# Attention's preparation in halves of eight heads, the second half inside the batch's own first main steps

**Trace summary.** How to read it: one execution, slowest core, us unless ns; L and a number is a source line. 1 busy time by engine, 2 the same in 40 slices (tenths; PEclk the granted TensorE clock), 3 DMA queues, 4 the chain that set the end, 5 groups by cost and what they waited for, 6 DMA issues and landing times. The chain is left out here.

```text
span 1987.3 us, 24859 instructions
## 1 busy us (share of the span) xinstructions
PE 1746.0 (88%) x8863; PEld 1110.2 (56%) x8883; DVE 1490.2 (75%) x2453; ACT 1317.4 (66%) x2110; POOL 634.4 (32%) x761
## 2 busy tenths in 40 slices
PE   8999788889988988999887887999787878888998
PEld 5888566667665655888433333787232333333786
DVE  6888677878787766888777773787788877773787
ACT  6999586667767778999546666555653445666554
POOL 1444210111111111444525433132698434423131
PEclk9999999999999998999899999999899898998999
DMA  3222000000000001221000000110355000000210
GB/s 105 76 70 67 20 19 1 19 20 19 1 19 19 11 11 43 76 69 64 17 1 1 1 1 1 60 59 1 115 166 174 1 1 1 1 1 1 75 43 22
DMA packets 35082, 73.14 MB, mean 37 GB/s; under 512 B 3600, under 2 KB 8080, under 8 KB 34960
## 3 DMA queue, kind: packets, MB, share of 16 engines
q1 hardware_dynamic: 34960, 71.56, 11.1%
HBM read 70.03 MB, written 1.51 MB: 36 GB/s over the span
## 5 line engine op out<-in xcount | busy, mean ns | idle before, releaser
L678 DVE TENSOR_TENSOR hid_lo<-arena,hid_hi 128x512 fp32r<-128x512 f32 x384 | 342.8, 905 | 70.4 <-ACT arena L624 69.0
L1771 DVE TENSOR_REDUCE arena<-ps 128x1 f32<-128x512 f32 (+3 forms) x352 | 215.5, 640 | 52.6 <-PE ps L1390 47.2
L1562 ACT ACTIVATE arena<-ps 128x1024 f32<-128x1024 f32 (+3 forms) x256 | 167.9, 703 | 105.6 <-PE ps L1405 105.0
L562 PE MATMUL ps<-x_hi,w_hi 128*128 128x512 f32 x512 | 209.1, 408 | 2.2 <-DVE arena L793 2.1
L563 PE MATMUL ps<-x_lo,w_hi 128*128 128x512 f32 x512 | 203.7, 398 | 0.0
L564 PE MATMUL ps<-x_hi,w_lo 128*128 128x512 f32 x512 | 203.5, 397 | 0.0
L621 ACT ACTIVATE hid_hi<-ps,wslot 128x512 fp32r<-128x512 f32 x256 | 177.4, 693 | 33.7 <-PE ps L564 6.3
L1677 POOL TENSOR_SCALAR_AFFINE_SELECT arena<-arena 128x256 f32<-128x256 f32 x256 | 110.3, 437 | 227.2 <-ACT arena L1562 224.4
L624 ACT ACTIVATE arena<-ps,wslot 128x512 f32<-128x512 f32 x256 | 175.1, 684 | 0.0
L1386 PE MATMUL ps<-arena 128*128 128x128 bf16 (+3 forms) x496 | 123.3, 307 | 40.5 <-DVE arena L1771 16.5
L645 POOL TENSOR_TENSOR x<-x,arena 128x512 f32<-128x512 f32 x64 | 108.5, 1699 | 147.0 <-DVE arena L636 147.0
(11 more groups left out here) (335 smaller groups left out, 4222.9 us busy)
## 6 DMA issues: line engine op xcount, KB each, us to landing
arena<-gates_dram SPq DMA_DIRECT2D x96, 256.0 KB, 3.5
arena<-bc_dram SPq DMA_DIRECT2D x79, 256.0 KB, 3.4
wslot<-pack_a SPq DMA_DIRECT2D x16, 514.5 KB, 3.5
wslot<-pack_b SPq DMA_DIRECT2D x8, 900.5 KB, 4.5
wslot<-pack_c SPq DMA_DIRECT2D x8, 768.0 KB, 4.1
res<-x_in SPq DMA_DIRECT2D x4, 256.0 KB, 4.9
out_dram<-res SPq DMA_DIRECT2D x4, 256.0 KB, 2.9
con<-consts_dram SPq DMA_DIRECT2D x1, 575.0 KB, 3.9
```

Of the source, the lines that this page charges most:

```text
L562: pe.matmul(ps[:, bank, :], w1, hi, start=start, stop=False)
L678: dve.tensor_tensor(hid_lo[item % 2][:, k, :], hid32[:, k, :], hid_hi[item % 2][:, k, :].bitcast(F32), ALU.subtract).then_inc(S["hid_ok"], 1)
L1562: act.activation(pt[:, u % NPT, :, 0:n], ps[:, 2 * r:2 * r + 2, 0:n], ACT.Exp, scale=SCALE).then_inc(S["exp_ok"], 1)
L1771: dve.tensor_reduce(neg_max[:, i, heads[0]:heads[-1] + 1:step], ps[:, bank, 0:len(heads) * keys].rearrange("p (m k) -> p m k", k=keys), AX ...
```

**Old kernel.**

| | us |
|---|---|
| median of 3 runs | 1999.74 (1995.7 to 1999.9) |
| profiled execution | 1989.07 |
| its span | 1987.3 |
| TensorE busy | 1746.0 (88%) |
| VectorE busy | 1490.2 (75%) |
| ScalarE busy | 1317.4 (66%) |
| GpSimd busy | 634.4 (32%) |
| maxima (L1771), 352 reductions | 215.5 busy |

**Reference program.**

```python
qkv = h @ attn_w
q, k, v = jnp.split(qkv, 3, axis=-1)        # reshaped to B, T, n_head, D: 4, 512, 16, 8
q = q * cos + _rotate_half(q) * sin
k = k * cos + _rotate_half(k) * sin
scores = jnp.einsum('bqhd,bkhd->bhqk', q, k) / jnp.sqrt(jnp.float32(D))
scores = jnp.where(causal, scores, jnp.float32(-1e+30))
p = jax.nn.softmax(scores, axis=-1)
y = jnp.einsum('bhqk,bkhd->bqhd', p, v).reshape(B, T, C)
```

**Change tried.** A batch's maxima and its second turning of the queries are cut into heads 0 to 7 and heads 8 to 15. The first half is prepared in the opening (batch 0) or inside the main steps of the batch before. The second half's maxima run in the batch's own main steps 0 to 5 and its turned queries in 1 to 6; the scores of step 8, issued during step 7, are the first that read them. The lead of two steps is gone, an opening has 11 steps instead of 16, the `again` copies of ScalarE are eight a batch, half as large, and the layer norms in batch 3 start at steps 7, 9 and 11 with shorter distances between their parts. The order of the uses of the two banks is now one list over all four batches.

```diff
+        HALF = {0: 2, 1: 4, 2: 8, 3: 8}
+
+        def max_uses(b, i, half, a=0, n=None):
+            first = HALF[i] * half
+            return [("max", b, i, u) for u in range(first + a, first + (HALF[i] if n is None else a + n))]
+
+        def opening_uses(b):
+            one = lambda kind, i: [(kind, b, i, 0)]
+            return [one("qkv", 0) + one("qkv", 1), one("qkv", 2), one("key", 0) + one("query", 0), max_uses(b, 0, 0),
+                    one("key", 1) + one("query", 1) + one("qkv", 3) + one("again", 0), max_uses(b, 1, 0),
+                    one("key", 2) + one("query", 2) + one("again", 1), max_uses(b, 2, 0, 0, 4),
+                    one("key", 3) + one("query", 3) + max_uses(b, 2, 0, 4, 4), one("again", 2) + max_uses(b, 3, 0),
+                    one("again", 3)]
+
+        def main_uses(b, j):
+            late = lambda i: [("again", b, i, 1)]
+            one = lambda kind, i: [(kind, b + 1, i, 0)]
+            mine = {0: max_uses(b, 0, 1), 1: late(0) + max_uses(b, 1, 1), 2: late(1) + max_uses(b, 2, 1, 0, 4),
+                    3: max_uses(b, 2, 1, 4, 4), 4: late(2) + max_uses(b, 3, 1, 0, 4), 5: max_uses(b, 3, 1, 4, 4),
+                    6: late(3)}.get(j, [])
+            if b + 1 == NB:
+                return mine
+            following = {0: one("qkv", 0) + one("qkv", 1), 4: one("key", 0) + one("query", 0),
+                         6: one("key", 1) + one("query", 1) + one("qkv", 2) + max_uses(b + 1, 0, 0),
+                         7: one("again", 0) + max_uses(b + 1, 1, 0),
+                         8: one("again", 1) + one("key", 2) + one("query", 2) + one("qkv", 3),
+                         9: max_uses(b + 1, 2, 0, 0, 4), 10: max_uses(b + 1, 2, 0, 4, 4),
+                         11: one("again", 2) + one("key", 3) + one("query", 3), 12: max_uses(b + 1, 3, 0, 0, 4),
+                         13: max_uses(b + 1, 3, 0, 4, 4), 14: one("again", 3)}.get(j, [])
+            return mine + following
+
+        SIDE_USES = [use for step in opening_uses(0) for use in step]
+        SIDE_USES += [use for b in range(NB) for j in range(4 * TPB) for use in main_uses(b, j)]
         USE_AT = {use: n for n, use in enumerate(SIDE_USES)}
-        USES_BY_STEP = [2, 3, 5, 9, 13, 18, 23, 26, 29, 36, 41, 44, 48, 53, 58, 60]
-        LEAD = 2
-
-        def ahead(b, j):
-
-            return [(b + 1 + (j + LEAD) // STEPS, (j + LEAD) % STEPS)] if b + 1 + (j + LEAD) // STEPS < NB else []
-
+        USES = len(SIDE_USES)
...
-        NORM_STEPS = [1, 3, 7]
+        NORM_STEPS = [7, 9, 11]
+        OPENING = 11
...
+            def freed(n):
+                for k in (n, n - 1):
+                    pe.wait_ge(S[f"side_free{k % 2}"], side_freed(c, k))
+
...
                     if kind == "again":
-                        pe.wait_ge(S["m_ok"], 4 * q + i + 1)
+                        pe.wait_ge(S["m_ok"], rows_made(q, i, u))
...
-                    for hp in range(PAIRS):
+                    for hp in range(PAIRS // 2 * u, PAIRS // 2 * (u + 1)) if kind == "again" else range(PAIRS):
...
-                if j == 0 and r == 0:
-                    for parity in range(2):
-                        pe.wait_ge(S[f"side_free{parity}"], USES * (q + 1) // 2)
+                if j % (2 * TPB) == 0 and r == 0:
+                    freed(USE_AT["again", b, TPB - 1, j // (2 * TPB)])
...
+            for step in opening_uses(0):
+                for use in step:
+                    side(use)
+                    if use == ("key", 0, 0, 0):
+                        pe.wait_ge(S["ln_xc"], 4 * c["ln"] + NB)
+                    if USE_AT[use] >= USE_AT["key", 0, 0, 0]:
+                        idle_products(pe, 2 + USE_AT[use] % 2, 1 if use[0] == "max" else 2)
             pe.wait_ge(S["ln_xc"], 4 * c["ln"] + NB)
             pe.wait_ge(S["ln_rs"], 4 * c["ln"] + NB)
             pe.wait_ge(S["dl_v"], 4 * c["attn"] + 2)
             for r in range(2):
                 scores(0, 0, r)
-            for j in range(1, LEAD):
-                side_step(1, j)
             for b in range(NB):
                 for j in range(STEPS):
                     def sides(quarter):
-                        for to, at in ahead(b, j):
-                            first = USES_BY_STEP[at - 1] if at else 0
-                            many = USES_BY_STEP[at] - first
-                            for n in range(many * quarter // 4, many * (quarter + 1) // 4):
-                                side(to, first + n)
+                        uses = main_uses(b, j)
+                        for use in uses[len(uses) * quarter // 4:len(uses) * (quarter + 1) // 4]:
+                            side(use)
...
-                    for at in ahead(b, j):
-                        side(*at)
+                    late_half(b, j)
+                    if b + 1 < NB:
+                        following(b + 1, j)
                     if b == LATE:
-                        if j - 2 in NORM_STEPS:
-                            act_norm_square(act, c, NORM_STEPS.index(j - 2))
+                        if j - 1 in NORM_STEPS:
+                            act_norm_square(act, c, NORM_STEPS.index(j - 1))
+                        if j - 3 in NORM_STEPS:
+                            act_norm_root(act, c, NORM_STEPS.index(j - 3))
                         if j - 4 in NORM_STEPS:
-                            act_norm_root(act, c, NORM_STEPS.index(j - 4))
-                        if j - 6 in NORM_STEPS:
-                            act_norm_high(act, c, NORM_STEPS.index(j - 6))
...
+            def max_rows(b, i, half):
+                n = USE_AT["max", b, i, HALF[i] * (half + 1) - 1]
+                heads = slice(8 * half, 8 * half + 8)
+                m1 = qk16[:, i, heads, QROWS:QROWS + 1]
+                m2 = qk16[:, i, heads, QROWS + 1:QROWS + 2]
+                for k in (n, n - 1):
+                    dve.wait_ge(S[f"side_free{k % 2}"], side_freed(c, k))
+                dve_done(dve, dve.tensor_copy(m1, neg_max[:, i, heads].unsqueeze(2)))
+                dve.tensor_tensor(m2, neg_max[:, i, heads].unsqueeze(2), m1, ALU.subtract).then_inc(S["m_ok"], 1)
+
+            def half_max(b, i, half):
+                maxima(b, i, range(HALF[i] * half, HALF[i] * (half + 1)))
+                max_rows(b, i, half)
+
...
+            def late_half(b, j):
+                if j == 0:
+                    half_max(b, 0, 1)
+                elif j == 1:
+                    half_max(b, 1, 1)
+                elif j == 2:
+                    maxima(b, 2, range(8, 12))
+                elif j == 3:
+                    maxima(b, 2, range(12, 16))
+                    max_rows(b, 2, 1)
+                elif j == 4:
+                    maxima(b, 3, range(8, 12))
+                elif j == 5:
+                    maxima(b, 3, range(12, 16))
+                    max_rows(b, 3, 1)
+
+            def following(b, j):
                 if j == 0:
                     rope(b, 0)
                     rope(b, 1)
+                elif j == 2:
                     rest(b, 0)
+                elif j == 3:
                     rest(b, 1)
-                elif j == 1:
                     part3(b, 0)
+                elif j == 4:
                     part3(b, 1)
+                    queries(b, 0)
+                elif j == 6:
+                    queries(b, 1)
                     rope(b, 2)
-                elif j == 2:
-                    queries(b, 0)
+                    half_max(b, 0, 0)
+                elif j == 7:
                     rest(b, 2)
-                elif j == 3:
-                    maxima(b, 0, range(4))
-                    max_rows(b, 0)
-                elif j == 4:
+                    half_max(b, 1, 0)
                     part3(b, 2)
-                    queries(b, 1)
+                elif j == 8:
+                    queries(b, 2)
                     rope(b, 3)
-                elif j == 5:
-                    maxima(b, 1, range(5))
+                elif j == 9:
                     rest(b, 3)
-                elif j == 6:
-                    maxima(b, 1, range(5, 8))
-                    max_rows(b, 1)
+                    maxima(b, 2, range(4))
+                elif j == 10:
+                    maxima(b, 2, range(4, 8))
+                    max_rows(b, 2, 0)
                     part3(b, 3)
-                    queries(b, 2)
-                elif j == 7:
-                    maxima(b, 2, range(2))
-                elif j == 8:
-                    maxima(b, 2, range(2, 5))
-                elif j == 9:
-                    maxima(b, 2, range(5, 8))
+                elif j == 11:
                     queries(b, 3)
-                    maxima(b, 2, range(8, 10))
-                elif j == 10:
-                    maxima(b, 2, range(10, 15))
-                elif j == 11:
-                    maxima(b, 2, range(15, 16))
-                    max_rows(b, 2)
-                    maxima(b, 3, range(2))
                 elif j == 12:
-                    maxima(b, 3, range(2, 5))
```

(194 more changed lines are left out.)

49 lines of the change are left out of this document (16 added, 33 removed).

**Estimate beforehand.** It took the maxima to pace the openings and TensorE to be busiest in main steps. Per attention -15 - 5 + 4 + 8 + 1.5 = -6.5 us, twice -13, 2 back: about -11, giving 1988 us, range 1972 to 2004.

**After the run.** The edit cost 3.5% of the run time.

The changed kernel takes 2068.78 us (median of four runs, 2066.07 to 2069.93) beside 1999.82 us for the kernel before in the same session: a ratio of 1.0349, with a 95% interval of 1.0323 to 1.0376. It is 69 us slower. The profiled execution took 2068.12 us, its span is 2066.4 us, 79.1 us longer than before. (The profiled execution of the kernel before took 1989.07 us, 11 us less than its median, so differences between the two profiles come out larger than the 69 us of the medians.)

A forecast was written before the change was run, and what follows sets the result against it.

The forecast's parts named there:

- 22 of 44 reductions leave each opening: In each attention's opening, paced by the maxima at one reduction per 0.67 us: 22 fewer reductions, about 15 us less.
- two lead steps of batch 1: Before the first main steps of each attention: batch 1's two lead steps leave, about 5 us less.
- Batch 3 gets 22 reductions: Batch 3's first six steps: VectorE has room, TensorE gains some 11 us against 6 us idle; 8 us longer.
- Batches 0 to 2 carry the same preparation: Main steps of batches 0 to 2: each still carries one batch's worth of preparation, since no arithmetic is removed.
- 4 us for the lead steps: Batch 0's main steps: batch 1's two lead steps come back there, taken as 4 us.
- 1 to 2 us for more copies: Four more ScalarE copies from a side bank per batch, for which TensorE waits: 1 to 2 us added.
- the lost lead: Whole kernel: a shorter lead takes slack away, counted as 2 us back.
- The strongest way to the other side: 128 main steps: deadlines stall TensorE 0.3 us each, 38 us against 13 saved, about 2015 us; slower given chance 0.20.

**Why the prediction was wrong.**

The prediction was 1988 us, 11 us faster, with a range of 1972 to 2004; the kernel takes 2069 us.

- *22 of 44 reductions leave each opening, and two lead steps of batch 1 with them: 20 us less.* The openings became 15.5 and 16.0 us shorter. The mechanism was right, the size a little large. In the first attention the first exponential came 5.0 us after the start of the opening's last turning (1015.17 to 1020.14 us) and comes 1.7 us after it now (1003.31 to 1005.01), so the two steps gave about 3 us there and the rest about 12.
- *Batch 3 gets 22 reductions and becomes 8 us longer.* It became 10.5 us longer in each attention, 36.3 to 46.8 us. Right in kind, slightly under (11 us of added TensorE work against 6 us of idle time would have given 5): TensorE is busy 7 to 8 us longer there. The layer norms' new places run in the same steps and were not tried apart.
- *Batches 0 to 2 carry the same preparation, so they grow by 4 us for the lead steps, 1 to 2 us for more copies, and the lost lead gives back 2 us over the whole kernel.* This is the step that failed. They grew by 45.5 and 37.8 us where 5.5 were put down for each attention. I counted the work of a step and not the order inside it, and the 2 us for the lost lead had no source: a lead of one step instead of two, with nothing else changed, cost the kernel before 41 us.
- *The strongest way to the other side was a deadline: the second half's rows are due two steps before their scores, 0.3 us a step, 2015 us.* (From 2000 us, 38 us of stalls and 13 us saved give 2025.) The direction was right and the place wrong. The scores waited only 2.1 us in each attention for the late copy. The wait sits one link earlier, at the turning itself.

**The main cause of the measured outcome is where the second turnings of the queries stand in TensorE's program.** The second turning takes in the rows of negated maxima, which VectorE writes when a tile's (now a half tile's) maxima are all reduced. TensorE's preparation work goes through the two side banks in one list of uses. In the kernel before, two or three other uses lay between the last maximum and the turning for three of the four tiles. Only the fourth tile's turning followed directly, and in the second attention's batches 0 to 2 TensorE waited for the rows three times, 2.4 us in all. In the changed kernel seven of the eight turnings of a batch, 21 of 24 in three batches, follow directly on the last maximum of their half. VectorE then still has one or two reductions of 0.64 us and two small operations to do. TensorE stands still for about 1 us, 21 times in three batches, and the scores behind it stand as well. With seven of a batch's eight second turnings put two to four uses later in the changed kernel, and nothing else moved but ScalarE's copies that follow them, the wait for these rows fell from 20.5 us in each attention to 1.5 and 1.0 us and the kernel from 3.49% to 1.08% over the kernel before: 48 of the 69 us. In batches 0 to 2 this took 27 us off all waits and 20 us off TensorE's busy time. The maxima's wait of 9.8 us for the copy of the turned half is gone from that run too; the copies were not moved without the turnings, so their own share is not shown. The same order put into the kernel before, without halves, cost 34 us.

**A good part of the loss in those steps is clock.** In batches 0 to 2 of both attentions TensorE waited 40.7 us longer (106.4 against 65.7) and was busy 39.4 us longer (335.4 against 296.0) with about as many matmuls. The granted clock was 0.85 of the full 2.4 GHz there, against 0.97 and 0.92 before. At 1733.5 us of the changed kernel, behind a wait of 2.5 us, the granted clock was 0.57 over 6 us (1734 to 1740) and the 128x512 bf16 product took 0.61 us; at full clock it takes 0.39 us.

```profile
1734.00:1740.00 6.00, 5.75 (x32) 2.51 (x30) 2.96 (x6) 1.36 (x2) 0.00 (x0) 0.57 0.00 0
```

```profile
1733.53 0.61 PE L1411 MATMUL ps<-arena 128*128 128x512 bf16 x1 [2.50 <-ACT arena L1535]
...
1740.44 0.39 PE L1411 MATMUL ps<-arena 128*128 128x512 bf16 x1
```

When TensorE did four idle products ahead of each turning, in the time in which it had waited for the rows, the time at the lower level went from 134 to 30 us, the same work took 297.7 us of TensorE instead of 335.4, and the kernel gained 17 us. The waits are not all that moves the clock: in the kernel before, the two attentions' stretches had 33.0 and 32.7 us of waits and 11 and 30 us at the lower level. What made that difference was not found.

The Trainium skill, "TensorE: Matmul & The Clock Gate", section "HAM oscillation — how this bites in real kernels", describes a loop in which TensorE waits between short bursts, falls to half rate in the gap and starts each burst cold. There the waits are for DMA; here they are for other engines, and none was over 2.5 us. The runs here agree in kind: more waiting came with more time at the lower level (134 us beside 106 us of waiting, 40 beside 66 before), and filling the waits took 17 us off.

**The rest belongs to the fit of the steps, and is open in its parts.** The change also gave up the lead: the kernel before prepares a batch two main steps ahead. There, a lead of one step cost 41 us and a lead of three 23 us, so more lead is not better, and two is the best of the three that were tried. Tight turnings and a lead of one together cost 47 us, less than the 75 us of their sum. The 21 us that the moved turnings left are the rest. How they divide between the lost lead, twice as many turnings and copies, and the new spread over the steps was argued from these runs and not shown one by one.

**What to carry to other kernels.**

When work is moved inside a pipeline whose engines run in program order, look at each pair "last producer, first consumer" that the new list puts side by side: TensorE pays the other engine's remaining work there, about 1 us each time in this kernel, and everything behind it pays too. Put independent work between them; two to four uses of the banks were enough here. Price a change of order in the stretch where the amount of work stays the same as well, and try the shift of a software pipeline by one in both directions before changing what it carries.

**What was not expected of the hardware.**

TensorE's lower clock can cost as much as the waits that go with it. In the changed kernel's batches 0 to 2 its matmuls, about as many as before, took 39.4 us more beside 40.7 us more of waiting. With 96 idle products in the stretch of each attention, ahead of the turnings, the same work took 37.7 us less and the kernel became 17 us faster.
